# Expert tile loop with gate and up weights as the stationary side, copied by ScalarE, and no transposes of h

## The chip, the cores and the metric

The kernel runs on one core of one Trainium2 chip. The metric is the device time of one execution in microseconds.

## What is computed

The reference is a two-layer network on x of 16 sequences x 256 tokens x 128 features. Layer 0 is a Mamba-2 mixer with a small memory, then a mixture of experts with one expert per token and a shared expert; layer 1 is attention with 16 heads, then a mixture with two experts per token and a shared one. After each of the four parts comes a layer norm of the sum. The change lies in the routed experts, of which there are 8, with 128 inputs, 256 hidden values and 128 outputs:

```
# layer 0, for each expert e
w = where(top_idx == e, top_score, 0)[:, None]
xe = xf * w
hmid = silu(xe @ g) * (xe @ u)
acc = acc + hmid @ d
# layer 1, for the two best experts of a token
mid = (x * gate) @ w_in[e]
sw  = (x * gate) @ w_swiglu[e]
out += (silu(mid) * sw) @ w_out[e]
```

Everything in this part is float32.

## The kernel before, in words

The 4096 tokens are 32 tiles of 128 rows. The function `experts` runs once per layer, with `choices` = 1 in layer 0 and 2 in layer 1. The routing before it (`route`) has given each token a place in a list sorted by expert and padded to 40 tiles of 128 rows per choice, so that each tile belongs to one expert. The expert numbers of eight tiles at a time stand as octal digits in one integer, `TEX[0, c, j]`.

GpSimd first sends the scaled rows to their sorted places in DRAM, 32 indirect transfers per choice (`send`, L1150), all choices one after another; in layer 1 that is 64 transfers. Meanwhile TensorE, ScalarE and VectorE do the shared expert (L1278 to L1293). Then comes the tile loop: turns of FLOW = 8 tiles, 5 turns per choice, so 5 turns in layer 0 and 10 in layer 1. Tile p of a turn has PSUM bank p and slot p of the buffers. In one turn TensorE works in four passes over the eight tiles:

1. L1306: transpose of the tile's rows XG into the bank. VectorE copies the token numbers to ID (L1210) and the transposed rows to XGT (L1211).
2. L1309: gate and up in one product, XGT stationary, the 512 columns of W1 of the tile's expert moving. Rows are tokens, columns hidden values. ScalarE takes Silu of the gate half to SG (L1260), VectorE multiplies it with the up half into HG (L1214).
3. L1314: two transposes of HG into the bank; ScalarE copies both to HT (L1263).
4. L1319: down, two accumulating products with the halves of HT stationary and WD of the expert moving. VectorE copies the output to a slot of OG (L1224), a ring of 32 slots (RING), and before it waits that the slot's last transfer has landed.

GpSimd writes each output tile to its tokens' places in DRAM by an indirect transfer (`give`, L1156), in the order of the tiles; these 40 per choice come after all `send` transfers on its queue. SyncE loads XG for the next turn (L1124) as soon as XGT of the tile has been copied, and in layer 1, behind the loads of the last but one turn, brings the first choice's result back (L1129) when all of its transfers have landed. In the last turn of layer 1 VectorE adds that result to ACC between its output copies (L1226). When all transfers have landed SyncE loads the result (L1136), and VectorE, GpSimd and ScalarE do the layer norm (L1235 to L1269).

TensorE's loop is a hardware loop per choice; each turn begins with reading the integer of expert numbers (L1300), and the digits are cut out by register operations where they are used. ScalarE's loop is a hardware loop too, with eight Silu and then eight copies in its body; VectorE's and GpSimd's orders are written out.

Of the kernel before, what the change touches and what calls it, by code (L numbers as in the profile page):

```python
# [9 lines left out]
ACT = mybir.ActivationFunctionType  # L10
AX_X = mybir.AxisListType.X

P = 128
# [1044 lines left out]
FLOW = 8  # L1058
RING = NT
GROUPS = NT // FLOW  # L1060


def experts(nc, sb, ps, sem, dram, k, layer, choices):
# [12 lines left out]
    XGT = sb("XGT", [P, FLOW, P])  # L1076
    SG = sb("SG", [P, FLOW, FF])
    HG = sb("HG", [P, FLOW, FF])
    HT = sb("HT", [P, FLOW, 2, P])
    SS = sb("SS", [P, SLOTS, 2, 512])  # L1080
    HS = sb("HS", [P, SLOTS, 2, 512])
    BN = sb("BN", [P, SLOTS, FLOW, 6])
# [8 lines left out]
        "gate_up", "silu", "h", "down", "accumulated"))  # L1091
    s_z = [sem(f"rows_scaled{c}") for c in range(choices)]
    s_in = [sem(f"rows_sorted{c}") for c in range(choices)]
    s_ld, s_xt, s_xc, e_gu, e_si, e_h, s_ht, s_hc, e_dn, s_og = ([sem(f"{n}{p}") for p in range(FLOW)] for n in (
        "rows_in", "rows_turned", "rows_kept", "e_gate_up", "e_silu", "e_h", "h_turned", "h_kept", "e_down", "e_out"))
    s_st = [sem(f"row_slot_out{r}") for r in range(RING)]
    s_sum = sem("first_choice_added")
    s_first, s_y = sem("first_choice_back"), [sem(f"group_back{g}") for g in range(GROUPS)]
# [13 lines left out]
    with nc.Block(no_gpsimd_drain=True) as block:  # L1112
# [136 lines left out]
        @block.scalar  # L1249
        def _(act):  # L1250
            with act.Fori(0, turns) as j:
                for p in slots:
                    act.wait_ge(s_gu[p], j + 1)
                    act.wait_ge(s_h[p], j + 1)
                    nc.scalar.activation(SS[:, p], ps[:, 2048 * p:2048 * p + 1024].rearrange("p (c t) -> p c t", c=2),  # L1255
                                         ACT.Silu).then_inc(s_si[p], 1)
            with act.Fori(0, choices * flow) as j:
                for p in range(FLOW):
                    act.wait_ge(e_gu[p], j + 1)
                    nc.scalar.activation(SG[:, p], bank(p, 0, FF), ACT.Silu).then_inc(e_si[p], 1)  # L1260
                for p in range(FLOW):
                    act.wait_ge(s_ht[p], j + 1)
                    nc.scalar.activation(HT[:, p].rearrange("p c t -> p (c t)"), bank(p, 0, 2 * P),  # L1263
                                         ACT.Copy).then_inc(s_hc[p], 1)
            for g in range(GROUPS):
                p = g % SLOTS
                act.wait_ge(s_nb, g + 1)
                for t in range(FLOW):
                    last = nc.scalar.activation(X[:, FLOW * g + t, :], ACC[:, FLOW * g + t, :], ACT.Identity,  # L1269
                                                bias=NB[:, p, t:t + 1], scale=MV[:, p, t, 1:2])  # L1270
                last.then_inc(s_x, 1)
            act.wait_ge(s_x, GROUPS)

        @block.tensor
        def _(pe):
# [22 lines left out]
            for c in range(choices):  # L1298
                with pe.Fori(c * flow, c * flow + flow) as j:
# [6 lines left out]
                        nc.tensor.transpose(bank(p, 0, P), XG[:, p, 0:D], k.c("ident")).then_inc(s_xt[p], 1)  # L1306
                    for p in range(FLOW):
                        pe.wait_ge(s_xc[p], j + 1)
                        nc.tensor.matmul(bank(p), XGT[:, p], W1[:, bass.ds(which[p], 1), :].rearrange("p a f -> p (a f)"),  # L1309
                                         start=True, stop=True).then_inc(e_gu[p], 1)  # L1310
                    for p in range(FLOW):
                        pe.wait_ge(e_h[p], j + 1)
                        for f in range(2):
                            last = nc.tensor.transpose(bank(p, f * P, P + f * P), HG[:, p, f * P:f * P + P], k.c("ident"))  # L1314
                        last.then_inc(s_ht[p], 1)
                    for p in range(FLOW):
                        pe.wait_ge(s_hc[p], j + 1)
                        for f in range(2):
                            last = nc.tensor.matmul(bank(p, 2 * P, 3 * P), HT[:, p, f],  # L1319
                                                    WD[:, bass.ds(which[p], 1), f].rearrange("p a f -> p (a f)"),  # L1320
                                                    start=(f == 0), stop=(f == 1))
                        last.then_inc(e_dn[p], 1)
# [835 lines left out]
```

## Time and profile before

| | us |
|---|---|
| median of 3 runs | 1139.07 |
| lowest, highest | 1137.31, 1139.59 |
| profiled execution | 1138.07 |
| its span, first to last instruction | 1136.3 |

| engine | busy us | share of span |
|---|---|---|
| TensorE matmuls | 899.0 | 79% |
| TensorE weight loads | 653.0 | 57% |
| VectorE | 728.2 | 64% |
| ScalarE | 482.7 | 42% |
| GpSimd | 481.5 | 42% |

The times of groups and rows are from the one profiled execution. PE is TensorE's matmuls, PEld its weight loads, which overlap them; PEldq and PEq are its sequencer; DVE is VectorE, ACT ScalarE, POOL GpSimd, SPq SyncE's queue. Rows of a timeline merge neighbouring instructions of one line: start, time they cover, how many. The table of stretches has, for each stretch in us, its length, then the busy time of PE, PEld, DVE, ACT and POOL with the number of instructions, the granted TensorE clock as a share of full speed, the busy share of the DMA engines and GB/s. What stands in brackets is how long the engine was idle before and what ended it; "issue" is time in which it waited for nothing that the profile shows. The expert loop of layer 0 lies at 450 to 517 us, that of layer 1 at 962 to 1098 us.

### The profile page before, as it was taken

What the parts mean: (1) busy time and instruction counts of PE and PEld (TensorE: products, weight loads), DVE (VectorE), ACT (ScalarE), POOL (GpSimd) and SP (SyncE); (2) the same over time, 40 slices, a digit from 0 to 9 for tenths busy, and PEclk for the clock granted to TensorE, in tenths of its full rate; (3) what the DMA queues carried; (4) which work ended last, traced back from release to release, by engine and by line L of the source; (5) the groups of instructions that cost most, each with busy time, mean ns of one, the idle gap of its engine ahead of it and who ended that gap; (6) DMA issues with size and microseconds to landing.
All of it is one profiled execution on the core that took longest, in us unless ns stands there. A gap on an engine that the chain in (4) does not pass through costs nothing. (4 is left out here: it accounts for less than half of the span.)

```text
span 1136.3 us, 24040 instructions
## 1 busy us (share of the span) xinstructions
PE 899.0 (79%) x8184; PEld 653.0 (57%) x8185; DVE 728.2 (64%) x1923; ACT 482.7 (42%) x1052; POOL 481.5 (42%) x665
## 2 busy tenths in 40 slices
PE   1689999999986598992557888888887498999950
PEld 1667888878864555661335555555556355666740
DVE  6358898889875534554476777777741644555545
ACT  0345545555521122442643666666663022344414
POOL 3102222112222073454434676666421077777653
PEclk9889999999975589996685999999997589999985
DMA  7060000000000012213344332223100012333515
GB/s 285 0 280 1 1 0 0 0 0 0 0 0 1 0 58 59 75 59 95 46 148 96 61 54 51 51 54 59 32 3 1 0 45 73 99 94 91 158 41 144
DMA packets 62373, 65.84 MB, mean 58 GB/s; under 512 B 12160, under 2 KB 54016, under 8 KB 61248
## 3 DMA queue, kind: packets, MB, share of 16 engines
q1 hardware_dynamic: 49504, 44.59, 14.6%
q0 software_dynamic: 12800, 20.31, 6.4%
q8 instruction: 45, 0.74, 0.3%
q14 instruction: 24, 0.20, 0.1%
HBM read 27.61 MB, written 24.23 MB: 46 GB/s over the span
## 5 line engine op out<-in xcount | busy, mean ns | idle before, releaser
L1675 DVE TENSOR_REDUCE attention_MXA<-ps 128x4 f32<-128x1024 f32 x128 | 154.8, 1222 | 56.5 <-PE ps L1829 56.2
L1742 ACT ACTIVATE XNT<-ps 128x512 f32<-128x512 f32 x256 | 141.0, 596 | 80.6 <-PE ps L1832 79.2
L1156 POOL DMA_INDIRECT by_token<-experts_ZS,experts_ID x120 | 116.3, 969 | 76.1 <-DVE experts_ZS L1224 42.3
L1150 POOL DMA_INDIRECT sorted<-experts_ZS,POS x96 | 95.7, 996 | 106.2 <-DVE experts_ZS L1180 79.7
L1506 POOL DMA_DIRECT2D ROWS<-QK x184 | 103.7, 566 | 45.9 <-POOLq L1368 18.4
L1820 PE MATMUL ps<-ROWS 50*128 50x256 bf16 x512 | 106.3, 287 | 16.9 <-PEq L1368 12.2
L1309 PE MATMUL ps<-W,experts_XGT 128*128 x240 | 106.9, 598 | 0.0
L1824 PE MATMUL ps<-ROWS 53*128 53x256 bf16 x512 | 101.8, 276 | 1.6 <-DMA ROWS<-attention_MTA 0.8
L1260 ACT ACTIVATE experts_SG<-ps 128x256 f32<-128x256 f32 x120 | 46.1, 384 | 128.3 <-PE ps L1309 128.3
L1829 PE MATMUL ps<-SI,DL 64*128 64x64 bf16 x1024 | 98.5, 196 | 0.0
L1832 PE MATMUL ps<-SI,DL 64*128 64x64 bf16 x1024 | 94.2, 190 | 0.0
L1829 PEld LDWEIGHTS ps<-SI,DL 64*128 64x128 bf16 x1024 | 86.9, 100 | 5.6
L1832 PEld LDWEIGHTS ps<-SI,DL 64*128 64x128 bf16 x1024 | 83.5, 96 | 3.1
L1858 PE MATMUL ps<-XNT,attention_VSA 128*9 128x256 f32 x1024 | 68.1, 384 | 18.1 <-DVE attention_YAA L1683 16.9
L435 POOL TENSOR_TENSOR mamba_YSQ<-mamba_YSQ 128x256 f32<-128x256 f32 x16 | 11.8, 738 | 165.1 <-ACT mamba_YSQ L663 165.0
L1214 DVE TENSOR_TENSOR experts_HG<-experts_SG,ps 128x256 f32<-128x256 f32 x120 | 50.6, 421 | 46.5 <-ACT experts_SG L1260 46.4
L1282 PE MATMUL ps<-XNT,W 128*128 x128 | 62.2, 643 | 22.9 <-PEq L882 22.9
L1820 PEld LDWEIGHTS ps<-ROWS 50*128 50x128 bf16 x512 | 47.7, 96 | 53.6 <-issue 31.3
L1309 PEld LDWEIGHTS ps<-W,experts_XGT 128*128 128x128 f32 x240 | 44.4, 190 | 52.9 <-issue 52.6
L736 PE MATMUL ps<-XNT,W 128*128 (+4 forms) x256 | 58.0, 380 | 0.0
L1224 DVE COPY experts_ZS<-ps 128x128 f32<-128x128 f32 x120 | 35.0, 291 | 35.5 <-PE ps L1319 35.5
L1282 PEld LDWEIGHTS ps<-XNT,W 128*128 128x128 f32 x128 | 25.9, 208 | 54.7 <-issue 54.7
(299 smaller groups left out, 2195.7 us busy)
## 6 DMA issues: line engine op xcount, KB each, us to landing
sorted<-Z SPq DMA_DIRECT2D x3, 2580.0 KB, 15.2
experts_XG<-sorted SPq DMA_DIRECT2D x120, 64.5 KB, 2.3
ROWS<-QK SPq DMA_DIRECT2D x200, 32.0 KB
ROWS<-QK POOLq DMA_DIRECT2D x184, 32.0 KB, 3.3
W<-w SPq DMA_DIRECT2D x2, 2304.0 KB, 9.8
experts_ZS<-by_token SPq DMA_DIRECT2D x8, 512.0 KB, 6.6
WD<-wd SPq DMA_DIRECT2D x2, 1152.0 KB, 13.6
out<-X SPq DMA_DIRECT2D x4, 512.0 KB, 3.2
```

The lines of the kernel that those rows point to most:

```text
L1150: nc.gpsimd.indirect_dma_start(out=xs[c], out_offset=bass.IndirectOffsetOnAxis(ap=k.POS[:, c, n:n + 1], axis=0), in_=ZS[c][:, n], in_offse ...
L1156: nc.gpsimd.indirect_dma_start(out=ys[c], out_offset=bass.IndirectOffsetOnAxis(ap=ID[:, g:g + 1], axis=0), in_=OG[:, g % RING, 0:D], in_of ...
L1282: last = nc.tensor.matmul(ps[:, 2048 * p + 512 * i:2048 * p + 512 * i + 512], W1[:, NE, i * P:i * P + P], k.XNT[:, bass.ds((turns * p + j) ...
L1309: nc.tensor.matmul(bank(p), XGT[:, p], W1[:, bass.ds(which[p], 1), :].rearrange("p a f -> p (a f)"), start=True, stop=True).then_inc(e_gu[ ...
L1506: engine.dma_start(k.RW[r:r + AD, i, p, :, at], k.QK[64 * hh:64 * hh + 64, i, PAIRS[c][i], cols]).then_inc(s, 16)
L1675: nc.vector.tensor_reduce(MX[:, p].rearrange("p t (b a) -> p b t a", b=2)[:, :, :, m], ps[:, 1024 * (m % 2):1024 * (m % 2) + 1024].rearran ...
L1742: nc.scalar.activation(PR[:, h // 4 % 2, other % 4], bank(1, h), ACT.Exp, scale=BASE[other % 2]).then_inc(s_ex, 1)
L1820: nc.tensor.matmul(o1, k.RW[r1, 0, p1, i1 // 2, x1 * T + t * P:x1 * T + t * P + P], k.RW[r1, 1, p1, i1 // 2, x1 * T:x1 * T + T], start=Tru ...
L1824: nc.tensor.matmul(o2, k.RW[r2, 1, p2, h2 // 2, x2 * T + t * P:x2 * T + t * P + P], k.RW[r2, 0, p2, h2 // 2, x2 * T:x2 * T + T], start=Tru ...
L1829: last1 = nc.tensor.matmul(o1[:, at:at + HROWS], k.DL[d1, 0, m], k.SI[d1, i1 // 2], start=False, stop=(m == 1))
L1832: last2 = nc.tensor.matmul(o2[:, at:at + HROWS], k.DL[d2, 1, m], k.SI[d2, h2 // 2], start=False, stop=(m == 1))
L1858: last = nc.tensor.matmul(obank(quad % 2 * T, quad % 2 * T + T)[32 * h:32 * h + AD + 1], VS[:, p, s, 4 * quad + h], PR[:, quad % 2, h, s * ...
```

## The change

ScalarE copies gate and up weights of each tile's expert (512 columns) from W1 to one of four buffers WC (slot p % 4, KEPT_W = 4). TensorE waits for that copy (`s_wc`) besides XGT, and computes gate and up as four products per tile with 128 columns of WC stationary and XGT moving, into the four quarters of the bank: now rows are hidden values and columns are tokens. Silu and the product on VectorE keep their form, and HG comes out with hidden values as rows, which is what down needs as its stationary side. So the transposes of HG, ScalarE's copies HT and their semaphores go. ScalarE's part is written out, no hardware loop: after the Silu of tile p it copies the weights for the tile four later (the first four of a choice ahead of its first turn), and it reads the expert numbers of the next turn after the Silu of tile 4.

```diff
--- before.py
+++ after.py
@@ -1058,6 +1058,7 @@
 FLOW = 8
 RING = NT
 GROUPS = NT // FLOW
+KEPT_W = 4
 
 
 def experts(nc, sb, ps, sem, dram, k, layer, choices):
@@ -1076,7 +1077,7 @@
     XGT = sb("XGT", [P, FLOW, P])
     SG = sb("SG", [P, FLOW, FF])
     HG = sb("HG", [P, FLOW, FF])
-    HT = sb("HT", [P, FLOW, 2, P])
+    WC = sb("WC", [P, KEPT_W, 2 * FF])
     SS = sb("SS", [P, SLOTS, 2, 512])
     HS = sb("HS", [P, SLOTS, 2, 512])
     BN = sb("BN", [P, SLOTS, FLOW, 6])
@@ -1091,8 +1092,9 @@
         "gate_up", "silu", "h", "down", "accumulated"))
     s_z = [sem(f"rows_scaled{c}") for c in range(choices)]
     s_in = [sem(f"rows_sorted{c}") for c in range(choices)]
-    s_ld, s_xt, s_xc, e_gu, e_si, e_h, s_ht, s_hc, e_dn, s_og = ([sem(f"{n}{p}") for p in range(FLOW)] for n in (
-        "rows_in", "rows_turned", "rows_kept", "e_gate_up", "e_silu", "e_h", "h_turned", "h_kept", "e_down", "e_out"))
+    s_ld, s_xt, s_xc, e_gu, e_si, e_h, e_dn, s_og = ([sem(f"{n}{p}") for p in range(FLOW)] for n in (
+        "rows_in", "rows_turned", "rows_kept", "e_gate_up", "e_silu", "e_h", "e_down", "e_out"))
+    s_wc = sem("weights_kept")
     s_st = [sem(f"row_slot_out{r}") for r in range(RING)]
     s_sum = sem("first_choice_added")
     s_first, s_y = sem("first_choice_back"), [sem(f"group_back{g}") for g in range(GROUPS)]
@@ -1254,14 +1256,26 @@
                     act.wait_ge(s_h[p], j + 1)
                     nc.scalar.activation(SS[:, p], ps[:, 2048 * p:2048 * p + 1024].rearrange("p (c t) -> p c t", c=2),
                                          ACT.Silu).then_inc(s_si[p], 1)
-            with act.Fori(0, choices * flow) as j:
-                for p in range(FLOW):
-                    act.wait_ge(e_gu[p], j + 1)
-                    nc.scalar.activation(SG[:, p], bank(p, 0, FF), ACT.Silu).then_inc(e_si[p], 1)
-                for p in range(FLOW):
-                    act.wait_ge(s_ht[p], j + 1)
-                    nc.scalar.activation(HT[:, p].rearrange("p c t -> p (c t)"), bank(p, 0, 2 * P),
-                                         ACT.Copy).then_inc(s_hc[p], 1)
+            def experts_of(c, j):
+                digits = nc.scalar.value_load(k.TEX[0:1, c, j:j + 1], min_val=0, max_val=NE ** FLOW - 1)
+                return [(digits >> (3 * p)) & (NE - 1) for p in range(FLOW)]
+
+            def weights(p, which):
+                nc.scalar.activation(WC[:, p % KEPT_W], W1[:, bass.ds(which[p], 1), :].rearrange("p a f -> p (a f)"),
+                                     ACT.Copy).then_inc(s_wc, 1)
+
+            for c in range(choices):
+                which = experts_of(c, 0)
+                for p in range(KEPT_W):
+                    weights(p, which)
+                for j in range(flow):
+                    for p in range(FLOW):
+                        act.wait_ge(e_gu[p], c * flow + j + 1)
+                        nc.scalar.activation(SG[:, p], bank(p, 0, FF), ACT.Silu).then_inc(e_si[p], 1)
+                        if p == KEPT_W and j + 1 < flow:
+                            which = experts_of(c, j + 1)
+                        if p < KEPT_W or j + 1 < flow:
+                            weights((p + KEPT_W) % FLOW, which)
             for g in range(GROUPS):
                 p = g % SLOTS
                 act.wait_ge(s_nb, g + 1)
@@ -1306,17 +1320,15 @@
                         nc.tensor.transpose(bank(p, 0, P), XG[:, p, 0:D], k.c("ident")).then_inc(s_xt[p], 1)
                     for p in range(FLOW):
                         pe.wait_ge(s_xc[p], j + 1)
-                        nc.tensor.matmul(bank(p), XGT[:, p], W1[:, bass.ds(which[p], 1), :].rearrange("p a f -> p (a f)"),
-                                         start=True, stop=True).then_inc(e_gu[p], 1)
+                        pe.wait_ge(s_wc, j * FLOW + p + 1)
+                        for i in range(4):
+                            last = nc.tensor.matmul(bank(p, i * P, i * P + P), WC[:, p % KEPT_W, i * P:i * P + P],
+                                                    XGT[:, p], start=True, stop=True)
+                        last.then_inc(e_gu[p], 1)
                     for p in range(FLOW):
                         pe.wait_ge(e_h[p], j + 1)
                         for f in range(2):
-                            last = nc.tensor.transpose(bank(p, f * P, P + f * P), HG[:, p, f * P:f * P + P], k.c("ident"))
-                        last.then_inc(s_ht[p], 1)
-                    for p in range(FLOW):
-                        pe.wait_ge(s_hc[p], j + 1)
-                        for f in range(2):
-                            last = nc.tensor.matmul(bank(p, 2 * P, 3 * P), HT[:, p, f],
+                            last = nc.tensor.matmul(bank(p, 2 * P, 3 * P), HG[:, p, f * P:f * P + P],
                                                     WD[:, bass.ds(which[p], 1), f].rearrange("p a f -> p (a f)"),
                                                     start=(f == 0), stop=(f == 1))
                         last.then_inc(e_dn[p], 1)
```

## Rows read from the trace of the kernel before

**Rows 1.** The chain of waits, summed by line, whole span

```profile
by line: PE ps L1309 6.2%; PE ps L1319 2.9%; PE ps L1282 2.7%; PE ps L1314 1.5%; issue 0.9%; PE ps L1306 0.8%; PE ps L1290 0.7%; POOL by_token L1156 0.7%; POOL experts_MV L1162 0.5%; DVE experts_HS L1190 0.4%; DMA experts_ZS<-by_token 0.4%;
```

**Rows 2.** Three stretches of the loop: us; busy us by engine; clock, DMA, GB/s

```profile
461.40:517.00 55.60, 55.60 (x311) 39.18 (x309) 32.73 (x134) 21.14 (x64) 32.59 (x34) 1.00 0.24 68
...
961.99:1028.60 66.61, 66.61 (x361) 46.25 (x362) 38.61 (x159) 26.42 (x80) 50.56 (x53) 1.00 0.34 92
1028.60:1095.20 66.60, 66.53 (x362) 46.04 (x360) 39.97 (x162) 26.42 (x80) 45.39 (x47) 1.00 0.38 110
```

**Rows 3.** Timeline of TensorE: start, duration, instruction; one turn of layer 1

```profile
1068.41 1.04 PE L1306 MATMUL ps<-C,experts_XG 128*128 128x128 f32 x8
1069.40 7.13 PE L1309 MATMUL ps<-W,experts_XGT 128*128 x16
1076.37 1.91 PE L1314 MATMUL ps<-C,experts_HG 128*128 128x128 f32 x16
1078.12 3.74 PE L1319 MATMUL ps<-WD,experts_HT 128*128 x32
1081.69 1.04 PE L1306 MATMUL ps<-C,experts_XG 128*128 128x128 f32 x8
```

**Rows 4.** Timeline of GpSimd, layer 1; in brackets idle before it

```profile
994.60 0.95 POOL L1156 DMA_INDIRECT by_token<-experts_ZS,experts_ID  x1 [0.30 <-issue]
...
1064.12 0.96 POOL L1156 DMA_INDIRECT by_token<-experts_ZS,experts_ID  x1 [0.30 <-issue]
1066.06 0.96 POOL L1156 DMA_INDIRECT by_token<-experts_ZS,experts_ID  x1 [0.98 <-DVE experts_ZS L1224]
...
1079.33 0.96 POOL L1156 DMA_INDIRECT by_token<-experts_ZS,experts_ID  x1 [3.46 <-DVE experts_ZS L1224]
...
1092.66 1.15 POOL L1156 DMA_INDIRECT by_token<-experts_ZS,experts_ID  x1 [3.52 <-DVE experts_ZS L1224]
1094.12 1.29 POOL L1156 DMA_INDIRECT by_token<-experts_ZS,experts_ID  x1 [0.30 <-issue]
...
1102.71 0.96 POOL L1156 DMA_INDIRECT by_token<-experts_ZS,experts_ID  x1 [0.30 <-issue]
```

**Rows 5.** Timeline of GpSimd, layer 0: one turn's first send

```profile
514.50 0.96 POOL L1156 DMA_INDIRECT by_token<-experts_ZS,experts_ID  x1 [3.47 <-DVE experts_ZS L1224]
```

**Rows 6.** Groups by line: busy us, mean ns; weight loads of both products

```profile
L1319 PEld LDWEIGHTS ps<-WD,experts_HT 128*128 128x128 f32 x480 | 54.8, 192 | 0.0
...
L1309 PEld LDWEIGHTS ps<-W,experts_XGT 128*128 128x128 f32 x240 | 44.4, 190 | 52.9 <-issue 52.6
```

**Rows 7.** Sequencer rows of TensorE for L1309, L1319, L1300: min/median/max ns

```profile
L1309 PEldq ALU_OP  x225: 36/36/41, 451.3 to 1084.8; - x113
...
L1319 PEldq FUSED_REGOPS  x240: 46/46/46, 459.5 to 1092.8; - x120
...
L1300 PEldq TENSOR_LOAD <-TEX x15: 297/307/497, 449.2 to 1080.2; - x15
```

**Rows 8.** Groups by line and shape, ScalarE: busy us, mean ns

```profile
L1260 ACT ACTIVATE experts_SG<-ps 128x256 f32<-128x256 f32 x120 | 46.1, 384 | 128.3 <-PE ps L1309 128.3
...
L638 ACT ACTIVATE mamba_TH<-mamba_CV 128x512 f32<-128x512 f32 x16 | 10.1, 633 | 3.5 <-DVE mamba_CV L479 2.9 <-DVE mamba_ZZ L469 0.2
```

**Rows 9.** Timeline of ScalarE and VectorE: loop start, and end of last turn

```profile
452.63 0.38 ACT L1260 ACTIVATE experts_SG<-ps 128x256 f32<-128x256 f32 x1 [9.03 <-PE ps L1309]
...
1089.85 0.39 ACT L1260 ACTIVATE experts_SG<-ps 128x256 f32<-128x256 f32 x1 [0.47 <-PE ps L1309]
1090.13 2.31 ACT L1263 ACTIVATE experts_HT<-ps 128x256 f32<-128x256 f32 x8
1090.26 0.42 DVE L1214 TENSOR_TENSOR experts_HG<-experts_SG,ps 128x256 f32<-128x256 f32 x1 [0.44 <-ACT experts_SG L1260]
...
1092.30 0.68 DVE L1226 TENSOR_TENSOR ACC<-ACC,experts_ZS 128x512 f32<-128x512 f32 x1
```

**Rows 10.** Timeline of SyncE's queue: the first choice's rows come back

```profile
1061.05 3.16 SPq L1129 DMA_DIRECT2D experts_ZS<-by_token  x2
```

## The prediction

> **What bounds the kernel now.** I read the profile in this order. The chain of waits, summed by line, says which lines set the end: four lines of the expert tile loop on TensorE (L1309, L1319, L1314, L1306) hold 11.4% of the span, more than any other group [rows 1]. The table of stretches then shows the three halves of that loop: layer 0, and layer 1's first and second choice. In each of them TensorE is busy without a gap at a granted clock of 1.00 (its upper level, 2.4 GHz), while ScalarE is busy 40% and VectorE 60% [rows 2]. GpSimd stands out: 59% in layer 0, but 76% and 68% in layer 1, where it also writes the sorted rows.
>
> The timeline of TensorE gives one turn of eight tiles: transposes of the rows start at 1068.41, gate and up at 1069.40, transposes of h at 1076.37, down at 1078.12, the next turn at 1081.69 [rows 3]. So 0.99 + 6.97 + 1.75 + 3.57 = 13.28 us, and there are 5 turns in layer 0 and 10 in layer 1.
>
> A second bound hides behind the first. GpSimd's timeline shows that in layer 1 it sends one indirect transfer after another from 994.60 to 1064.12, 55 steps of 1.264 us, each ending with 0.30 us of its own issue and without waiting for anybody [rows 4]. Only the last three turns make it wait for VectorE's output copy: 0.98, 3.46 and 3.52 us. In layer 0 it waits 3.4 to 3.5 us in each turn after the first [rows 5]. So layer 0 is bound by TensorE alone, and layer 1 by TensorE with only some 7 us of slack on GpSimd.
>
> **The change, part by part.**
>
> *Removed on TensorE:* the 16 transposes of h of a turn (L1314), 1.75 us per turn [rows 3]. They lie on the path.
>
> *Gate and up on TensorE:* a tile's one product with 512 moving columns becomes four with 128. Each f32 product is two weight loads and two matmuls: L1309 has 240 of either for 120 tiles, L1319 480 for 240 products [rows 6]. Now 16 matmuls of a turn take 6.97 us, which is 16 x 0.429 = 6.86 plus 0.1 of start. After it there are 8 x 4 x 2 = 64 matmuls of 128 columns, each with a new stationary side. The trace has just this shape in L1319, with both operands f32 128x128: 32 of them in 3.57 us, 0.1116 each, although each weight load is 0.192 us long [rows 3, 6]. So 64 x 0.1116 = 7.14 us. Bounds: L1314 (a single load per transpose) runs at 1.75/16 = 0.109, giving 7.0; a 5% worse pitch would give 7.5. I take 7.14, as L1319 is the same instruction pair.
>
> The Trainium skill, page "TensorE: Matmul & The Clock Gate", section "Back-to-back issue gap", speaks against this part: in a stream of loads and products it has about 81 ns per product of 128 columns and 131 ns per one of 512, so four narrow ones would cost 2.5 times a wide one. By that ratio the 6.86 us would become 17 us. The trace disagrees: four narrow ones cost 4 x 0.1116 = 0.446 against 0.429 [rows 3], 4% more.
>
> *Turn on TensorE:* transposes of the rows with the wait for the first XGT copy 0.99 + 0.1, gate and up 7.14, down 3.57: 11.80 us, 1.47 less than 13.28.
>
> *Register work moved:* the digits of the expert numbers are today worked out in L1309's stretch (225 operations of 36 ns, 15 a turn, where 6.97 us hide them); gate and up no longer need them, so they move to down, which has 240 address operations of its own [rows 7]. What hides them is TensorE's 3.57 us of down. In cost zero (L1319 hides its 16 a turn, 0.7 us, at full pitch) to 15 x 0.036 = 0.54 us a turn. I take zero, as the sequencer is also seen reading the next turn's digits (0.31 us, L1300) at 1080.2, over a microsecond before the down pass ends [rows 3, 7].
>
> *Two waits ahead of gate and up instead of one:* L1306 has two waits per transpose today and still runs eight in 0.99 us [rows 3], so zero.
>
> *Added on ScalarE:* 120 copies of 128x512 f32 from SBUF to SBUF, in place of the 120 copies of 128x256 from PSUM (L1263). The price of one is near L638, same shape and memories, 0.633 us [rows 8]. Back to back ScalarE overlaps them: eight L1263 copies of 0.42 us took 2.31 us, 0.27 apart [rows 9]. So for a tile Silu (0.384) and weight copy cost between 0.27 + 0.49 = 0.76 and 0.384 + 0.633 = 1.02 us, call it x. In a gate/up tile TensorE needs 0.89 us. The copy for tile p+4 comes right behind Silu p, done at most 1.2 us after tile p's product; TensorE wants it 3 tiles (2.7 us) later. What is queued behind a ScalarE wait on gate/up is that copy, and behind the copy the next Silu, so a late copy delays h. The last h of a turn closes soonest: TensorE reaches down of tile 7 at 7 x 0.446 = 3.1 us after gate/up 7, and Silu plus VectorE's product take 0.83 us (1089.85 to 1090.68) plus hand-overs [rows 9]. That leaves 2.1 us of cover. If x is 1.02, ScalarE falls back 0.13 a tile, 1.0 us by tile 7. Reading the next turn's digits in the middle adds about 0.5 us (0.31 for the read and some operations of 36 ns, as on TensorE [rows 7]). Together 1.5 of 2.1: hidden. The first four copies of a choice run while TensorE is still in down (3.6 us) or before the loop, where ScalarE was idle for 9.03 us [rows 9]; zero.
>
> *VectorE* does the same work as before. It still copies the last output before the next turn's XGT, so the first part of the turn stays.
>
> *Layer 0:* GpSimd needs 8 x 1.264 = 10.1 us a turn, under 11.8, so all of it arrives: 5 x 1.47 = 7.35 us. Bounds: 8.1 (pitch of L1314) to 1.5 (narrow pitch 5% worse, 1.8 lost; register work all exposed, 2.7; and 1.3 for ScalarE).
>
> *Layer 1:* TensorE would end 14.7 us earlier. What is late next is GpSimd. Its chain from 994.60 on is unbroken today until 1064.12, and outputs only come sooner, so the 80 sends now follow without a pause: the last starts at 994.60 + 79 x 1.264 = 1094.46. In the last turn VectorE's eight sums (L1226, 0.68 us each) stand beside the sends, and four of these take 1.15 to 1.30 us instead of 0.96 [rows 4, 9]; the same sums will still fall beside four or five sends, 1.2 us. So 1095.66 in place of 1102.71: a gain of 7.05 us, the other 7.6 us of TensorE's saving become a queue ahead of GpSimd. Bounds 8.2 (no slowing) to 6.4 (six sends slowed). The first choice's load from SyncE is issued at 1061.05 [rows 10], behind the eighth turn's XGT copies and all 40 sends of the first choice (the last starts at 994.60 + 39 x 1.264 = 1043.9 in either kernel); it moves up to about 1050, and the sums need it at 1077: hidden. The tail after the last send is untouched.
>
> *Sum:* 7.35 + 7.05 = 14.4 us. The profiled execution took 1138.07 us (span 1136.3), which gives 1123.7; the median shown is 1.0 above that execution, so by it 1124.7. I say 1124.2.
>
> **The rivals.**
>
> *ScalarE becomes the bound.* Then tiles 4 to 7 wait for their copies, and a turn is 1.10 (transposes) + 0.89 (tile 0) + 7x + 0.83 + 0.2 of hand-overs + 0.45 (down 7) = 3.5 + 7x, with 0.5 more for the digits. It shows from x = 1.12, gives back everything at x = 1.33, and is slower beyond. For it: the copies' addresses need register work on ScalarE's queue, and a weight copy can't start before Silu has started. Against: even with no overlap x is 1.02. Mild, x = 1.2: turn 12.4, layer 0 gains 4.4, layer 1 stays with GpSimd, 1126.7. Strong, x = 1.6: turn 15.2, 15 x 1.9 = 29 us more, 1167.
>
> *Weight loads are exposed.* 64 loads of 0.192 us one after another are 12.3 us, turn 17.0, 15 x 3.7 = 55 us more: 1193. It is slower than before from a pitch of (13.28 - 4.67)/64 = 0.1345 us. This is where the rule quoted above would lead; L1319 speaks against it.
>
> *GpSimd is no bound.* All 15 turns gain: 15 x 1.47 = 22, so 1116. Only if sends became faster than 1.264, and 55 steps alike speak against that.
>
> *The gain is taken back by a wait of the same size* (x about 1.33): 1138.
>
> **How the numbers follow.** Chances: forecast 0.72, mild ScalarE (1126 to 1135) 0.12, GpSimd no bound 0.04; together 0.88 for faster. No change 0.04. Slower 0.08: ScalarE strong 0.05, weight loads 0.03. A measurement of this kernel can tell about 0.2%, some 2.3 us, from no change. The forecast's own range is 1121.5 to 1129 by the two layers' bounds. The range for 8 in 10 reaches to mild ScalarE and part of the way to the case without GpSimd: 1118 to 1130.
>
> **What would show it.** TensorE's turn at 11.8 us in layer 0, with 64 gate/up matmuls in 7.1 to 7.25 us. No wait of TensorE's weight loads on ScalarE or of down on h. GpSimd back to back in layer 1 from the first row sent to the last, with no wait on VectorE over 0.3 us; its first wait in layer 0's turns down from 3.5 to 2.0. ScalarE's weight copy at 0.60 to 0.64 us. The forecast is wrong if gate/up runs above 0.12 us per matmul, if Silu starts more than 1.5 us after its product, or if GpSimd's pace changes when TensorE runs ahead.

## The result and the profile after

| | before | after |
|---|---|---|
| median, us | 1138.19 | 1121.41 |
| lowest to highest | 1135.13 to 1139.59 | 1116.93 to 1123.67 |
| profiled execution | 1138.07 | 1123.67 |
| its span | 1136.3 | 1121.9 |
| TensorE, busy us | 899.0 | 878.9 |
| ScalarE, busy us | 482.7 | 508.7 |

The ratio is 0.985, with a 95% interval of 0.9819 to 0.988: faster by 1.5%. The forecast was 1124.2, with a range of 1118 to 1130.

The chain of waits of the kernel after, summed by line, answers to [rows 1]. The transposes of h are gone from it, gate and up (now L1325) hold 6.6% instead of 6.2%:

```profile
by line: PE ps L1325 6.6%; PE ps L1331 2.9%; PE ps L1296 2.7%; issue 1.1%; PE ps L1320 0.8%; POOL by_token L1158 0.8%; PE ps L1304 0.7%; POOL experts_MV L1164 0.5%; DVE experts_HS L1192 0.4%; ACT experts_SS L1257 0.4%; DMA experts_ZS<-by_to
```

TensorE's timeline of one turn in layer 0, as [rows 3] (start, duration, instruction), shows the turn at 496.66 - 484.95 = 11.71 us: transposes 0.89, gate and up 7.24, down 3.58. Before it was 13.28.

```profile
484.95 1.04 PE L1320 MATMUL ps<-C,experts_XG 128*128 128x128 f32 x8
485.84 7.41 PE L1325 MATMUL ps<-experts_XGT,experts_WC 128*128 128x128 f32 x64
493.08 3.74 PE L1331 MATMUL ps<-WD,experts_HG 128*128 x32
496.66 1.04 PE L1320 MATMUL ps<-C,experts_XG 128*128 128x128 f32 x8
```

The table of stretches (us; busy us of PE, PEld, DVE, ACT, POOL; clock; DMA share; GB/s), as [rows 2], has four turns of layer 0 at full clock, then the first turn of layer 1, where it was 0.87, and the rest of layer 1's loop:

```profile
461.54:508.50 46.96, 46.96 (x418) 46.45 (x416) 30.06 (x129) 26.01 (x60) 30.91 (x33) 1.00 0.27 79
955.30:968.80 13.50, 13.47 (x104) 13.42 (x104) 7.21 (x31) 6.98 (x16) 10.30 (x11) 0.87 0.36 95
968.80:1072.00 103.20, 103.20 (x918) 102.51 (x917) 66.01 (x283) 61.16 (x140) 78.34 (x82) 1.00 0.40 114
```

GpSimd's timeline in layer 1 answers to [rows 4]. In brackets stands its idle time before each transfer:

```profile
987.88 0.96 POOL L1158 DMA_INDIRECT by_token<-experts_ZS,experts_ID  x1 [0.30 <-issue]
...
1061.14 0.96 POOL L1158 DMA_INDIRECT by_token<-experts_ZS,experts_ID  x1 [0.30 <-DVE experts_ZS L1226]
...
1073.77 1.25 POOL L1158 DMA_INDIRECT by_token<-experts_ZS,experts_ID  x1 [0.30 <-issue]
1075.32 1.29 POOL L1158 DMA_INDIRECT by_token<-experts_ZS,experts_ID  x1 [0.30 <-issue]
1076.92 1.30 POOL L1158 DMA_INDIRECT by_token<-experts_ZS,experts_ID  x1 [0.30 <-DVE experts_ZS L1226]
1078.52 0.95 POOL L1158 DMA_INDIRECT by_token<-experts_ZS,experts_ID  x1 [0.30 <-issue]
...
1088.61 0.96 POOL L1158 DMA_INDIRECT by_token<-experts_ZS,experts_ID  x1 [0.30 <-issue]
```

From 987.88 to 1088.61 it no longer waits for VectorE at all: the waits of 0.98, 3.46 and 3.52 us of before are gone, while TensorE's last down pass is over at 1074.5. The last 14 us of the loop now belong to GpSimd alone. Where the bracket names VectorE, at 1061.14 and 1076.92, the idle time is the same 0.30 us as everywhere, so that it is issue and no wait. The chain in order of time ends with GpSimd's sends up to the last landing:

```profile
1063.65 7.27 PE ps L1325 x64
...
1076.58 0.21 DVE experts_ZS L1226
1076.79 0.12 issue
1076.92 1.30 POOL by_token L1158
...
1087.35 0.95 POOL by_token L1158
1088.61 2.25 DMA by_token<-experts_ZS,experts_ID
1091.78 4.09 DMA experts_ZS<-by_token
```

What stands ahead of 1076.92 in it has to be read with care. That send is the 71st of 80 and belongs to the turn before the last, and its output had been copied a turn earlier; the copy at 1076.58, to which the chain goes back, is the same slot's in the last turn. So the chain crosses to VectorE and TensorE at a link that held nothing up, and its shares by line (6.6% for L1325) put layer 1's loop down to TensorE, although GpSimd's rows have no gap. The bound has to be read from these rows.

In layer 0 (as [rows 5]) GpSimd still waits for each turn's first output, but 1.9 us instead of 3.5:

```profile
494.76 0.96 POOL L1158 DMA_INDIRECT by_token<-experts_ZS,experts_ID  x1 [1.94 <-DVE experts_ZS L1226]
```

**Where the time went, between the two profiled executions.** From the first row sent to the last output sent, layer 0 took 523.34 - 398.79 = 124.55 us before and 515.14 - 398.51 = 116.63 after: 7.92 less. The same stretch of layer 1 went from 1102.71 - 910.86 = 191.85 to 1088.61 - 905.14 = 183.47: 8.38 less. What lies between (norm, attention, routing) was 387.52 and is 390.00: 2.48 more, in code that is the same. What comes before and after gave 0.6. The sum is 14.4 us, to the tenth what was forecast for the span, but only because the 2.48 of the untouched part stand against it. The two loops gave 16.3, and the medians differ by 16.8. With the second profile of the changed kernel (after_again, next section) the same stretches give 6.80 and 7.76, 14.6 in all, with medians 16.9 apart; so one pair of profiles fixes the loops' gain to some 2 us only.

### The profile page after: what moved, and what is told of

Read it like the earlier page. It is cut to its first block and busy times, and to the rows that moved or that the text cites. A ratio compares the mean times of both kernels' runs of the same rounds, so it can differ in the third digit from the quotient of the medians.

```text
span 1121.9 us, 25343 instructions
## 1 busy us (share of the span) xinstructions
PE 878.9 (78%) x8664; PEld 691.3 (62%) x8665; DVE 724.6 (65%) x1923; ACT 508.7 (45%) x1052; POOL 480.2 (43%) x665
## 5 line engine op out<-in xcount | busy, mean ns | idle before, releaser
L1325 PE MATMUL ps<-experts_XGT,experts_WC 128*128 128x128 f32 x960 | 112.7, 279 | 0.0
L1325 PEld LDWEIGHTS ps<-experts_XGT,experts_WC 128*128 128x128 f32 x960 | 109.9, 194 | 1.0
L1870 PE MATMUL ps<-XNT,attention_VSA 128*9 128x256 f32 x1024 | 69.9, 392 | 18.1 <-DVE attention_YAA L1695 16.9
L1264 ACT ACTIVATE experts_WC<-W 128x512 f32 x120 | 74.1, 625 | 4.7 <-issue 4.3
```

The source lines that it names most:

```text
L1264: nc.scalar.activation(WC[:, p % KEPT_W], W1[:, bass.ds(which[p], 1), :].rearrange("p a f -> p (a f)"), ACT.Copy).then_inc(s_wc, 1)
L1325: last = nc.tensor.matmul(bank(p, i * P, i * P + P), WC[:, p % KEPT_W, i * P:i * P + P], XGT[:, p], start=True, stop=True)
```

## The experiments

Each was measured beside the kernel before on one chip, in three sets on three chips: after_again to no_turns (kernel before 1138.96 us), no_copies to drop39 (1138.74), adds_late to all_three (1138.29). The changed kernel itself ran in the first set only, as after_again with 1122.03 us, so from no_copies on a difference from it goes across chips. The theory: TensorE sets layer 0, GpSimd's queue of transfers cuts layer 1's gain off, and ScalarE's copies are covered by the ring of four buffers.

### The change once more

> The changed kernel unaltered, for the ratio and for a second profile. If the two layers' loops carry the whole gain (7.8 us in layer 0, 8.4 in layer 1 by the first profiles), the ratio is 0.985 to 0.986 and the turn of layer 0 again 11.70 us. The attention stretch between, 2.4 us longer in the first profile after than in the one before, should move either way: it is not touched.

Measured: 1122.03 us against 1138.96, ratio 0.9863 (0.984 to 0.9886). Turns of 11.70 us but one: here the first turn of layer 0 took 13.41 us, and the first of layer 1 11.79, the other way round than in the first profile. The stretches (columns as above) of that first turn and the next:

```profile
448.71:462.12 13.41, 13.41 (x105) 13.41 (x106) 7.32 (x31) 7.00 (x16) 1.62 (x2) 0.87 0.18 46
462.12:473.80 11.68, 11.68 (x106) 11.60 (x105) 7.49 (x33) 6.96 (x16) 7.65 (x9) 1.00 0.33 90
```

The granted clock was 0.87 in the first turn, so part of it ran at the lower level (1.2 GHz), after TensorE had been idle for 3.24 us ahead of the loop. In layer 0 this costs 1.6 us of time, in layer 1 GpSimd's queue covers it. From first row to last output layer 0 took 117.75 us here and layer 1 184.09. The middle stretch was 387.17 here, so it does move by itself.

### GpSimd relieved, in both kernels

Both edits are alike, in the kernel before and in the one after:

```diff
-                sp.wait_ge(s_in[c], 16 * NT)
+                sp.wait_ge(s_in[c], 16 * (NT if c == 0 else chunks))
...
+                    if choices > 1 and c == 0 and j == 0:
+                        for n in range(chunks):
+                            sp.wait_ge(s_z[1], n + 1)
+                            sp.dma_start(xs[1][4 * P * n:4 * P * n + 4 * P, :].rearrange("(n p) d -> p n d", p=P),
+                                         ZS[1][:, 4 * n:4 * n + 4, :]).then_inc(s_in[1], 16)
...
-            for c in range(choices):
-                for n in range(NT):
-                    send(c, n)
+            for n in range(NT):
+                send(0, n)
```

> The kernel before with less for GpSimd: in layer 1 the rows of the second choice are not sent by 32 indirect transfers but by 8 plain ones on SyncE's queue, in token order (so the tiles hold other tokens than their expert's; the amount of work is the same). Takes 32 x 1.264 = 40 us off GpSimd's chain. My theory: in the kernel before TensorE sets the end of layer 1, GpSimd waited for it in the last turns, so nothing changes: 1138, within 2. Rival (GpSimd sets the end already before the change): 8 us or more faster.

Measured: 1137.87 us, ratio 0.9997 (0.9979 to 1.0015). No change. GpSimd now waits some 3.5 us in every turn of layer 1:

```profile
1066.96 0.95 POOL L1161 DMA_INDIRECT by_token<-experts_ZS,experts_ID  x1 [3.47 <-DVE experts_ZS L1228]
...
1080.23 0.95 POOL L1161 DMA_INDIRECT by_token<-experts_ZS,experts_ID  x1 [3.47 <-DVE experts_ZS L1228]
...
1093.56 1.15 POOL L1161 DMA_INDIRECT by_token<-experts_ZS,experts_ID  x1 [3.55 <-DVE experts_ZS L1228]
```

> The changed kernel with the same relief of GpSimd (second choice's rows by 8 plain transfers in token order). My theory: the changed kernel is bound by GpSimd in layer 1, so the rest of TensorE's saving appears: the first output of the last turn is ready at 1072.0, eight transfers behind it start until 1081.9 instead of 1088.6, so 6.7 us faster than the changed kernel, about 1114.7, and 23.5 us faster than light_before. Rival (GpSimd is no bound and the whole gain is already there): no change against the changed kernel, and light_after differs from light_before by no more than 17 us.

Measured: 1117.9 us, ratio 0.9827 (0.9804 to 0.985 of the kernel before), 4.1 us less than the changed kernel of the same runs and 20.0 less than light_before. GpSimd waits for each turn again:

```profile
1049.37 0.96 POOL L1163 DMA_INDIRECT by_token<-experts_ZS,experts_ID  x1 [1.94 <-DVE experts_ZS L1230]
...
1061.14 0.96 POOL L1163 DMA_INDIRECT by_token<-experts_ZS,experts_ID  x1 [1.97 <-DVE experts_ZS L1230]
...
1072.62 1.15 POOL L1163 DMA_INDIRECT by_token<-experts_ZS,experts_ID  x1 [1.69 <-DVE experts_ZS L1230]
```

Layer 1's stretch is 1082.67 - 905.14 = 177.53 us, against 184.09 in after_again: 6.6 less, as expected, though its first turn took 13.32 us at the lower clock. With GpSimd out of the way TensorE's saving appears, and before the change the same relief brings nothing. So the queue of transfers is what cut the gain off. The whole time moved by 4.1 only, 2.6 less than expected. Between the two profiled executions, whose spans are 4.3 apart, layer 1 gave 6.6 and layer 0 1.0 (its first turn was at the lower clock in after_again), and the untouched middle stretch took 2.65 back (389.82 against 387.17 us) and the part ahead of layer 0's first row 0.6; for the medians it stays open.

### The transposes alone

```diff
-                for p in range(FLOW):
-                    act.wait_ge(s_ht[p], j + 1)
-                    nc.scalar.activation(HT[:, p].rearrange("p c t -> p (c t)"), bank(p, 0, 2 * P),
-                                         ACT.Copy).then_inc(s_hc[p], 1)
...
-                    for p in range(FLOW):
-                        pe.wait_ge(e_h[p], j + 1)
-                        for f in range(2):
-                            last = nc.tensor.transpose(bank(p, f * P, P + f * P), HG[:, p, f * P:f * P + P], k.c("ident"))
-                        last.then_inc(s_ht[p], 1)
...
-                            last = nc.tensor.matmul(bank(p, 2 * P, 3 * P), HT[:, p, f],
+                            last = nc.tensor.matmul(bank(p, 2 * P, 3 * P), HG[:, p, f * P:f * P + P],
```

> One part alone: the kernel before, gate and up as before (512 moving columns, no copies by ScalarE), but the transposes of h and ScalarE's copies of them left out, down reads HG as it stands (so the product is taken with h not turned, the same amount of work). My theory: the removed transposes carry the gain and the narrow products cost 0.2 to 0.3 us a turn. Turn 13.28 - 1.75 = 11.53 us; layer 0 gains 8.8, layer 1 is cut off by GpSimd at 8.4, so about 1121, within 1.5 of the changed kernel. Rival (the narrow products with copied weights bring something of their own, or cost more): over 3 us apart from the changed kernel.

Measured: 1119.95 us, ratio 0.9844 (0.9818 to 0.9869); turns of 11.52 us. Taking the transposes and their copies away carries the gain; the narrow products with a copied stationary side cost 11.70 - 11.52 = 0.18 us a turn (0.28 more in gate and up, 0.10 less at the start of the turn), and layer 1 ends with GpSimd in either (184.25 against 184.09 us). That is 0.9 us in layer 0, and the medians are 2.1 apart, more than the 1.5 expected and less than the rival's 3.

### ScalarE's copies: none, a shorter ring, twice as many

The first takes the copies and TensorE's wait for them away:

```diff
-                        pe.wait_ge(s_wc, j * FLOW + p + 1)
...
-                            last = nc.tensor.matmul(bank(p, i * P, i * P + P), WC[:, p % KEPT_W, i * P:i * P + P],
+                            last = nc.tensor.matmul(bank(p, i * P, i * P + P), W1[:, p, i * P:i * P + P],
```

> The changed kernel without ScalarE's weight copies and TensorE's wait for them: gate and up take the weights of expert p straight from W1 as the stationary side (so a fixed expert per slot, the same amount of work). My theory: the copies are covered, so nothing changes: turn 11.70 us, time within 1.5 of the changed kernel, 1122. Rival (ScalarE's copies cost part of each turn): turn 0.3 us shorter or more and 1.5 us or more faster in layer 0 alone.

Measured: 1121.79 us, ratio 0.9844 (0.982 to 0.9867); turn 11.63 us, 0.08 less than with copies. The copies are covered; what is left of them is worth 0.4 us in layer 0, too little for the medians to show.

```diff
-KEPT_W = 4
+KEPT_W = 2
...
-                        if p == KEPT_W and j + 1 < flow:
+                        if p == FLOW - KEPT_W and j + 1 < flow:
-                        if p < KEPT_W or j + 1 < flow:
+                        if p < FLOW - KEPT_W or j + 1 < flow:
```

> The changed kernel with two buffers for copied weights instead of four, so a copy for tile p+2 follows the Silu of tile p. My theory: the cover is the ring. A copy is ready 1.2 us after its tile's product has ended (Silu starts 0.3 later, the copy 0.28 behind it, 0.62 long), TensorE comes back after 0.89: about 0.4 us lost per pair of tiles or 0.2 a tile, a turn of 13.0 to 13.3 us in place of 11.7. Layer 0 loses 6.5 to 8, layer 1 gives up its lead on GpSimd (some 7 us) and then loses 6 to 8: 1134 to 1138. Rival (the ring's size doesn't matter, ScalarE is fast enough with any): 1122.

Measured: 1137.9 us, ratio 0.9987 (0.9973 to 1.0002); turns of 13.23 to 13.57 us. Half the ring gives the whole change back. In its timeline TensorE waits for the copy ahead of each further pair of tiles, three times a turn, and the pass takes 8.48 us instead of 7.41:

```profile
477.49 8.48 PE L1325 MATMUL ps<-experts_XGT,experts_WC 128*128 128x128 f32 x64
...
479.55 0.38 ACT L1274 ACTIVATE experts_SG<-ps 128x256 f32<-128x256 f32 x1
479.61 1.86 PEld L1325 LDWEIGHTS ps<-experts_XGT,experts_WC 128*128 128x128 f32 x16 [0.29 <-ACT experts_WC L1264]
479.83 0.62 ACT L1264 ACTIVATE experts_WC<-W 128x512 f32 x1
...
480.80 0.38 ACT L1274 ACTIVATE experts_SG<-ps 128x256 f32<-128x256 f32 x1 [0.35 <-PE ps L1325]
...
481.76 1.86 PEld L1325 LDWEIGHTS ps<-experts_XGT,experts_WC 128*128 128x128 f32 x16 [0.29 <-ACT experts_WC L1264]
...
489.70 1.22 PE L1320 MATMUL ps<-C,experts_XG 128*128 128x128 f32 x8 [0.16 <-issue]
```

ScalarE itself waits for TensorE between the pairs (0.35 us at 480.80), so it isn't its amount of work that binds here but the way from a tile's product through Silu and copy to the tile two later. The three waits explain 1.07 of the 1.56 us that this turn (476.44 to 489.70) is longer than 11.70. The rest stands at the two ends of the turn: its start takes 1.05 us instead of 0.89, and from the start of down to the next turn pass 3.90 instead of 3.58, with TensorE idle for 0.16. I had expected the whole loss from the copies at 0.2 a tile, so that the turn came out right in part by luck.

```diff
             def weights(p, which):
+                nc.scalar.activation(WS[:, p % KEPT_W], W1[:, bass.ds(which[p], 1), :].rearrange("p a f -> p (a f)"),
+                                     ACT.Copy)
                 nc.scalar.activation(WC[:, p % KEPT_W], W1[:, bass.ds(which[p], 1), :].rearrange("p a f -> p (a f)"),
```

> The changed kernel with every weight copy made twice (the first into a buffer nobody reads), so that ScalarE needs 0.79 + 0.5 = 1.3 us a tile instead of 0.79. A test of the rival with ScalarE as bound, turn = 3.5 + 7x with up to 0.5 for the digits: 12.6 to 13.1 us. Layer 0 then loses 4.5 to 7 us against the changed kernel; layer 1 has 7 us of lead to give up, so it loses 2 to 7: 1128 to 1136. Rival (the four buffers cover this too): 1122.

Measured: 1145.84 us, ratio 1.0061 (1.0041 to 1.0081), 0.6% slower than the kernel before and 10 us above the range that I expected; turns of 14.05 to 14.21 us in layer 0, about 1 to 1.6 more than expected. The miss is in my formula. TensorE's timeline of a turn:

```profile
478.39 7.73 PE L1328 MATMUL ps<-experts_XGT,experts_WC 128*128 128x128 f32 x64
485.95 3.34 PE L1334 MATMUL ps<-WD,experts_HG 128*128 x28
489.90 0.71 PE L1334 MATMUL ps<-WD,experts_HG 128*128 x4 [0.60 <-DVE experts_HG L1217]
491.39 1.22 PE L1323 MATMUL ps<-C,experts_XG 128*128 128x128 f32 x8 [0.78 <-issue]
492.44 0.79 PE L1328 MATMUL ps<-experts_XGT,experts_WC 128*128 128x128 f32 x5
```

and ScalarE's with VectorE's product of the last tile:

```profile
488.69 0.42 ACT L1277 ACTIVATE experts_SG<-ps 128x256 f32<-128x256 f32 x1
...
489.14 0.42 DVE L1217 TENSOR_TENSOR experts_HG<-experts_SG,ps 128x256 f32<-128x256 f32 x1 [0.89 <-ACT experts_SG L1277]
```

From the start of gate and up (478.39) to the first Silu (479.55) are 1.16 us, seven steps of 1.31 lead to the last Silu (488.69), 1.21 us later its down products start (489.90), 0.7 us on they end, then TensorE is idle for 0.78 with nothing to wait for (the loop's branch and the reading of the next expert numbers), and 1.05 later gate and up start again. That is 1.16 + 9.14 + 1.21 + 0.71 + 0.78 + 1.05 = 14.05. So a turn bound by ScalarE is 4.9 + 7x, not 3.5 + 7x: I had left out the sequencer's 0.78 us between turns, which is hidden only as long as TensorE's sequencer runs ahead and doesn't stand before a wait, and had the way from the last Silu through down 0.4 too short and that to the first Silu 0.2. In this kernel the digits on ScalarE cost nothing visible.

### Fewer transfers, and the rest of what the profiles showed

```diff
-        return len([g for g in range(tiles) if g % RING == slot])
+        return len([g for g in range(tiles) if g % RING == slot and g % TILES != TILES - 1])
...
-                for i in range(TILES):
+                for i in range(TILES - 1):
                     give(c, i)
...
-                            dve.wait_ge(s_st[g % RING], 16 * (g // RING))
+                            dve.wait_ge(s_st[g % RING], 16 * outs(g, g % RING))
```

(and SyncE waits for the last output copy before it loads the result.)

> The changed kernel with one indirect transfer less per choice: 4096 tokens over 8 experts fill at most 39 tiles of 128, so the 40th is always padding and its output need not be sent. If GpSimd's queue of transfers sets the end of both layers' loops, each one left out is worth its 1.264 us: 1.3 in layer 0 and 2.5 in layer 1, 3.8 us in all, 1118.2. Rival (the last transfers are hidden behind something else): 1122.

Measured: 1118.11 us, ratio 0.9812 (0.9788 to 0.9835), 3.9 less than the changed kernel. From the first output sent to the last, layer 1 took 98.44 us against 100.92, layer 0 54.25 against 55.51: each transfer left out is worth its 1.26 us, in both layers. So in layer 0 too the last turn's sends, eight of 1.264 us behind its first output, stand in GpSimd's queue when TensorE has ended.

```diff
-                    if c and j == flow - 1:
-                        dve.wait_ge(s_first, 32)
...
-                        if c and j == flow - 1:
-                            nc.vector.tensor_tensor(rows4(ACC, p), rows4(ACC, p), rows4(ZS[1], p), ALU.add).then_inc(s_sum, 1)
...
+                dve.wait_ge(s_first, 32)
+                dve.wait_ge(s_st[(choices * TILES - 1) % RING], 16 * outs(choices * TILES, (choices * TILES - 1) % RING))
+                for n in range(chunks):
+                    nc.vector.tensor_tensor(rows4(ACC, n), rows4(ACC, n), rows4(ZS[1], n), ALU.add).then_inc(s_sum, 1)
```

> The changed kernel with VectorE's eight sums of the first choice moved behind all output copies and behind the landing of the last transfer, into the 6.5 us in which VectorE waits for the result to come back. GpSimd's transfers then stand beside no sum: the three or four of them that take 1.25 to 1.30 us should take 0.96, so the last starts 1.0 us earlier, and the sums (8 x 0.6 = 5 us) just fit the wait. 1121, profile: no transfer over 1.0 us in the last turn. Rival (the slow transfers come from something else than the sums): they stay slow.

Measured: 1122.86 us, ratio 0.9865 (0.9849 to 0.9881): no gain that the time shows, so for the time it is inconclusive. The profile does show the cause: no transfer of the last turn takes over 0.96 us, and the 80 outputs take 99.83 us instead of 100.92 (after_again) or 100.73 (after).

```profile
1084.72 0.96 POOL L1158 DMA_INDIRECT by_token<-experts_ZS,experts_ID  x1 [0.30 <-issue]
...
1087.24 0.96 POOL L1158 DMA_INDIRECT by_token<-experts_ZS,experts_ID  x1 [0.30 <-issue]
```

So the sums are what slows those transfers; whether the microsecond arrives at the end can't be told at this size.

```diff
-            ahead(pe, s_og)
...
+            ahead(sp, s_og)
```

> The changed kernel with the eight increments that TensorE makes ahead of the tile loop given to SyncE, which is idle there. The pause of TensorE between the shared expert and the loop is 3.0 to 3.2 us in every profile, and eight increments of 0.05 us with 0.1 between them are 1.2 of it. Layer 0: pause 2.0 us, 1.2 us gained, and if the granted clock falls in that pause in some executions (first turn 13.4 instead of 11.9 us), it may fall less often. Layer 1: hidden behind GpSimd. 1120.8. Rival (the pause is something else): 3.2 us as before, 1122.

Measured: 1119.35 us, ratio 0.982 (0.9799 to 0.984). The median is 2.7 below that of after_again where 1.2 was expected, but with runs from 1115.8 to 1122.1, and on another chip; the profile carries 1.1 of it. TensorE's pause ahead of layer 0's loop is 2.16 us, not 3.2, and the first turn took 11.95 us at full clock:

```profile
450.95 1.32 PE L1320 MATMUL ps<-C,experts_XG 128*128 128x128 f32 x8 [2.16 <-issue]
```

drop39 and adds_late together:

> drop39 and adds_late together: 3.8 + 1.0 = 4.8 us less than the changed kernel, 1117.

Measured: 1115.72 us, ratio 0.9789 (0.9768 to 0.981). In its profile no transfer of the last turn is slowed, and the 78 outputs of layer 1 take 97.18 us.

> drop39, adds_late and seeds together, the candidate for a better kernel: 6.0 us less than the changed kernel, 1116; its ratio to the kernel before 0.980.

Measured: 1113.81 us, ratio 0.978 (0.9757 to 0.9804): 2.2% faster than the kernel before, against 1.4 to 1.5% for the change alone; its five runs lie between 1109.0 and 1115.9. This is the version to keep.

## Why the prediction was right, and which steps of it were not

- **What bounds each layer:** right. GpSimd's queue cuts the gain off in layer 1, shown by light_before (no change) and light_after (layer 1's stretch 6.6 us shorter, the medians 4.1). In layer 0 TensorE's turns set the pace, but not "alone": by drop39 the last turn's sends are GpSimd's.
- **Removed transposes, 1.75 us a turn:** right, shown by no_turns (13.28 to 11.52), together with ScalarE's copies of h.
- **Gate and up, 64 x 0.1116 = 7.14 us and 0.1 of start:** right, 7.24 measured. The line of down had the price of the same pair of instructions.
- **Start of a turn, 0.99 us:** a tenth too much. It is 0.89, and the turn 11.70 instead of 11.80, which gives layer 0 7.9 us in place of 7.35 in the first profile. The step goes with the side on which XGT stands: no_turns, where XGT is still stationary, starts in 473.44 to 474.43 = 0.99 us, no_copies, where it moves and nobody copies weights, in 475.35 to 476.22 = 0.87:

```profile
473.44 1.04 PE L1302 MATMUL ps<-C,experts_XG 128*128 128x128 f32 x8
474.43 7.13 PE L1305 MATMUL ps<-W,experts_XGT 128*128 x16
```

```profile
475.35 1.04 PE L1313 MATMUL ps<-C,experts_XG 128*128 128x128 f32 x8
476.22 7.34 PE L1317 MATMUL ps<-experts_XGT,W 128*128 128x128 f32 x64
```

  A likely reason, argued and not tested, is that a stationary XGT has to be loaded after its copy, while now the stationary side is there long before.
- **Register work moved to down, zero:** right. The 225 operations are in L1331's rows now, and the pass still takes 3.58 us.
- **ScalarE, x between 0.76 and 1.02, hidden:** right in the result. The groups by line give the copy 0.622 us (0.60 to 0.64 expected) and Silu and copy follow each other 0.79 apart:

```profile
L1264 ACTq ALU_OP  x225: 35/38/43, 443.0 to 1067.4; - x113
...
L1264 ACT ACTIVATE experts_WC<-W x120: 612/622/639, 443.1 to 1067.7; 128x512 f32 x120
```

```profile
492.66 0.37 ACT L1274 ACTIVATE experts_SG<-ps 128x256 f32<-128x256 f32 x1
492.92 0.63 ACT L1264 ACTIVATE experts_WC<-W 128x512 f32 x1
...
493.44 0.38 ACT L1274 ACTIVATE experts_SG<-ps 128x256 f32<-128x256 f32 x1
493.71 0.64 ACT L1264 ACTIVATE experts_WC<-W 128x512 f32 x1
```

  The last Silu of a turn started 0.36 us after its product, not 1.5. But the margin I gave was wrong. With copy_twice's terms a turn bound by ScalarE is 4.9 + 7x once TensorE's sequencer has lost its lead, and 4.1 + 7x while the lead hides the 0.78. So by estimate the cover ends between x = (11.70 - 4.9)/7 = 0.97 and (11.70 - 4.1)/7 = 1.09, and the change turns slower from 1.2, not from 1.33. With no overlap between ScalarE's instructions (x = 1.02) it might have shown; no run gave ScalarE an amount of work between 0.79 and 1.31 us a tile.
- **Layer 1, last send at 994.60 + 79 x 1.264 + 1.2:** right. From the first output sent to the last I had 101.06 us, measured are 100.73 and 100.92; three transfers were slowed beside VectorE's sums in the first profile and four in after_again, where I had four or five. The whole layer gained 8.4 us in the first pair of profiles instead of 7.05, of which a microsecond is the 64 rows sent before, which nobody touched; with after_again it gained 7.8.
- **The sum:** 14.4 forecast, 16.8 in the medians; the two loops gave 16.3 by the first profile and 14.6 by the second. By the first, two terms were too low by 0.6 and 1.3; by the second, layer 0 was too high by 0.6, since its first turn fell to the lower clock, for which the sum had no term, and layer 1 too low by 0.7. A part that nobody touched varies by more than all of these. So the mechanism and the terms of the turn are shown, but that the time came within 3 us of the forecast is in part luck.
- **The bounds:** the two layers' bounds, 8.1 + 8.2 and 1.5 + 6.4 us, taken from 1138.6 (the base of 1124.2) give 1122.3 to 1130.7, not the 1121.5 to 1129 that stand as the forecast's own range. The median of 1121.4 lies just below either, and inside the wider 1118 to 1130.
- **Chances:** the rival "mild ScalarE" lay closer than I took it for, and copy_twice shows ScalarE as the bound; kept2 shows another thing that the rivals left out, a copy that comes too late though ScalarE has time. The rivals with exposed weight loads and with GpSimd as no bound are excluded by the turn of 11.70 and by light_after.

## What to carry to other kernels

When a pass of one engine gets shorter, look for the next engine in the same stretch and sum its work from its first instruction to its last: here 80 transfers of 1.264 us said to within 0.4 us how long layer 1's outputs would take, and one transfer less was then worth 1.26 us where 0.18 us a turn less on TensorE (no_turns) gave layer 1 nothing. The price of gate and up, taken from the same pair of operands elsewhere in the kernel, was right to within 0.1 us a turn. A buffer ring that hides a copy should be checked against half its size: two buffers fewer gave the whole change back.

## What the runs showed that I had not expected

- The granted clock of the first turn of a loop falls to 0.87 in some executions and stays at 1.00 in others, after idle stretches of TensorE of 3.0 to 3.7 us, and costs 1.6 us where TensorE is the bound. It came in 7 of 24 loops with such a pause (in layer 0, in layer 1, or in both as in light_before: 15.0 us for the turn instead of 13.4), with 3.02 us idle as well as with 3.67, and stayed away after 3.37; the four loops of seeds and all_three, with 1.94 to 2.16 us idle, had none, which is too few to tell. The Trainium skill, page "TensorE: Matmul & The Clock Gate", section "HAM oscillation — how this bites in real kernels", has a stretch of waiting drop the clock so that the next products start cold; the traces agree in part, as the same pause did it in some executions and not in others. Why it differs was not tested.
- GpSimd's indirect transfer takes 0.96 us, but 1.25 to 1.30 beside VectorE's sums of two SBUF operands (0.68 us each), and 0.96 again once the sums are moved (adds_late). The Trainium skill, page "SBUF — State Buffer", section "SBUF: two separate sides", has VectorE and GpSimd share a port pair that one of them holds for a whole instruction, among others a VectorE instruction with two SBUF inputs against a GpSimd one that reads SBUF; the trace agrees with the direction, with 0.3 us lost per transfer, about half of a sum's 0.68. That the port is the reason is not shown.
- TensorE's loop needs 0.78 us between turns for its branch and the reading of the expert numbers, seen in full only when its sequencer stood before a wait for the last tile (copy_twice) and in part in kept2 (0.15 to 0.43 us idle), and eight semaphore increments ahead of a loop cost about a microsecond.
- The stretch from layer 0's last output to layer 1's first row (norm, attention, routing), the same code in all kernels, took 385.5 to 390.5 us from run to run, a spread larger than most of the steps argued about here.
